# Issuing three small DRAM round-trip transfers from GpSimd in place of SyncE in a two-layer cross-attention kernel

**Profile.** How to read it: one execution, slowest core, us unless ns; L and a number is a source line. 1 busy time by engine, 2 the same in 40 slices (tenths; PEclk the granted TensorE clock), 3 DMA queues, 4 the chain that set the end, 5 groups by cost and what they waited for, 6 DMA issues and landing times.

```text
span 1467.1 us, 16794 instructions
## 1 busy us (share of the span) xinstructions
PE 1356.3 (92%) x5600; PEld 521.5 (36%) x5600; DVE 909.6 (62%) x1062; ACT 918.5 (63%) x1298; POOL 166.6 (11%) x124
## 2 busy tenths in 40 slices
PE   3899799999989999999999999999999999989965
PEld 1333233433334343333334333333433333333332
DVE  4765565666656666766666666666666666666332
ACT  2266477575656757666676756667575666757742
POOL 5102011110101101010111101011010101000000
PEclk8799899999999999999999999999999999999986
DMA  8544546464563645445464644647454464722120
GB/s 212 146 111 136 111 138 142 121 132 125 141 120 128 154 134 127 130 137 123 142 153 124 134 119 133 128 133 155 128 129 128 132 129 118 151 86 78 50 82 15
DMA packets 111382, 183.83 MB, mean 125 GB/s; under 512 B 19488, under 2 KB 24624, under 8 KB 111168
## 3 DMA queue, kind: packets, MB, share of 16 engines
q1 hardware_dynamic: 82880, 131.36, 37.7%
q10 hardware_dynamic: 28416, 51.39, 11.9%
HBM read 121.84 MB, written 60.85 MB: 125 GB/s over the span
## 4 chain that ended last, share of the span: by engine, by line
PE 78%; DMA 11%; ACT 5%; DVE 3%; issue 2%; SPq 1%; POOL 0%; ACTq 0%; DVEq 0%; POOLq 0%
PE att L566 30%; PE spare L452 10%; PE ring L539 10%; PE spare L473 9%; PE ring L553 9%; DMA shift<-neg_max 6%; PE spare L479 5%; PE ring L490 2%; DMA q_stack<-shift 2%; PE spare L515 2%; ACT probs L615 1%; DVE row_max L906 1%; ACT probs L732 1%; DMA inv_dram<-dens 1%; SPq L302 1%
## 5 line engine op out<-in xcount | busy, mean ns | idle before, releaser
L906 DVE TENSOR_REDUCE row_max<-ring 128x2 f32<-128x1024 f32 x512 | 611.4, 1221 | 302.5 <-PE ring L553 298.7
L615 ACT ACTIVATE probs<-ring 128x1024 f32<-128x1024 f32 x512 | 505.9, 1022 | 141.2 <-PE ring L539 140.6
L566 PE MATMUL att<-probs,values 128*33 128x512 f32 x2048 | 514.8, 613 | 0.4
L539 PE MATMUL ring<-q_stack,k_stack 51*128 51x512 f32 x1024 | 229.9, 447 | 44.2 <-DMA q_stack<-shift 38.6
L553 PE MATMUL ring<-k_stack,q_stack 49*128 49x512 f32 x1024 | 231.8, 450 | 19.0 <-DMA q_stack<-parts_q 11.3
L566 PEld LDWEIGHTS att<-probs,values 128*33 128x33 f32 x2048 | 92.8, 110 | 233.4 <-issue 226.7
L539 PEld LDWEIGHTS ring<-q_stack,k_stack 51*128 51x128 f32 x1024 | 97.6, 187 | 171.1 <-DVE row_max L906 79.1
L553 PEld LDWEIGHTS ring<-k_stack,q_stack 49*128 49x128 f32 x1024 | 99.3, 190 | 126.7 <-issue 84.4
L479 PE MATMUL spare<-probs2T,values 128*128 128x512 f32 x256 | 127.7, 624 | 4.0 <-issue 2.3
L806 POOL TENSOR_TENSOR split_k<-split_k 128x512 fp32r<-128x512 f32 x32 | 40.7, 1273 | 659.4 <-ACT split_k L700 659.4
L691 ACT ACTIVATE raw<-att 128x512 f32<-128x512 f32 x128 | 77.5, 605 | 9.7 <-PE att L566 9.5
(11 more groups left out here) (78 smaller groups left out, 988.8 us busy)
## 6 DMA issues: line engine op xcount, KB each, us to landing
k_stack<-parts_k SPq DMA_DIRECT2D x192, 128.0 KB, 5.6
q_stack<-parts_q SPq DMA_DIRECT2D x192, 128.0 KB, 5.0
moments_dram<-raw SPq DMA_DIRECT2D x256, 66.0 KB
xs<-x_dram ACTq DMA_DIRECT2D x32, 512.0 KB, 4.9
parts_k<-split_k SPq DMA_DIRECT2D x32, 512.0 KB, 3.2
parts_q<-split_q SPq DMA_DIRECT2D x32, 512.0 KB, 4.4
ctx_v<-ctx_dram ACTq DMA_DIRECT2D x32, 512.0 KB, 4.2
ctx_k<-ctx_dram ACTq DMA_DIRECT2D x16, 512.0 KB, 3.6
```

The source lines that it names most:

```text
L539: last = nc.tensor.matmul(ps[:, a, :], k_stack[p][rows, h, kb * P:kb * P + P], q_stack[p][rows, h, :], start=True, stop=True)
L566: last = nc.tensor.matmul(att[STRIP * a:STRIP * a + COLS, :], values[p][:, kb, HALF * a + h, :], probs[h % 2][:, kb, a, :], start=(kb == 0 ...
L615: nc.scalar.activation(probs[h % 2][:, kb, :, :], slot("st", b, t), ACT.Exp, scale=SCALE).then_inc(exp_done.sem, 1)
L906: nc.vector.reduce_max(row_max[:, t // 16, :, t % 16], slot("mx", d, t), axis=AX.X).then_inc(max_done.sem, 2)
```

**Old kernel.**

- time, median of 3 runs: 1470.92 us (1466.69 to 1482.29)
- profiled execution: 1468.88 us, span 1467.1 us
- mean granted clock of TensorE: 0.955
- busy: TensorE, ScalarE, VectorE, GpSimd: 92%, 63%, 62%, 11% of the span
- chain that ended last, by engine: TensorE 78%, DMA 11%, ScalarE 5%, VectorE 3%
- chain, the DMA part by line: shift<-neg_max 6%, q_stack<-shift 2%, inv_dram<-dens 1%
- DMA queues, share of 16 engines: SyncE's 37.7% (131.36 MB), ScalarE's 11.9% (51.39 MB)

**Reference program.**

```python
# layer 0, for x (16, 256, 512) and context kv (16, 256, 512)
q, k, v = Wq x + bq, Wk kv + bk, Wv kv + bv          # split into 16 heads of 16
attn = softmax(q * scale @ k, axis=-1)               # (16, 16, 512, 512)
mean = attn @ v
ex2  = attn @ (v * v)
std  = sqrt(relu(ex2 - mean * mean))
x = (masked_instance_norm(x, mask) * std + mean) * mask
# layer 1
q, k, v = Wq1 x + bq1, Wk1 kv + bk1, Wv1 kv + bv1    # q, k of size 32
x = v @ softmax(q @ k, axis=2)^T + x
```

**Change tried.** Three functions move from SyncE's program to GpSimd's, with the same transfers, waits and blocks; within a block they stand ahead of GpSimd's own operations. SyncE keeps all other transfers.

```diff
         @block.sync
-            def store_shift(d, p, half): ...
-            def load_shift(d, p, half): ...
-            def store_inverses(d): ...
             def body(b, p):
                 for m in range(BLOCKS):
-                    for half in range(2):
-                        when = AT[f"load shift {half}"]
-                        d = due(b, m, when)
-                        if d is not None:
-                            load_shift(d, parity(p, when), half)
-                    for half in range(2):
-                        when = AT[f"store shift {half}"]
-                        d = due(b, m, when)
-                        if d is not None:
-                            store_shift(d, parity(p, when), half)
                     d = due(b, m, AT["load inv"])
                     if d is not None:
                         spread_inverses(d)
-                    d = due(b, m, AT["store inv"])
-                    if d is not None:
-                        store_inverses(d)
...
         @block.gpsimd
+            def store_shift(d, p, half):
+                pool.wait_ge(*neg2.after(d, half + 1))
+                pool.sem_inc(turns, 1)
+                pool.wait_ge(*shift_out[half].after(d, 0))
+                pool.dma_start(shift_dram[half][p].rearrange("s r i -> r s i"), neg_max[:, :, :].bitcast(fp32))\
+                    .then_inc(shift_out[half].sem, 16)
+
+            def load_shift(d, p, half):
+                pool.wait_ge(*shift_out[half].after(d, 16))
+                pool.sem_inc(turns, 1)
+                pool.wait_ge(*shift_in[half].after(d, 0))
+                for a in range(2):
+                    src = shift_dram[half][p][:, 16 * a:16 * a + 16, :]
+                    pool.dma_start(q_stack[p][STRIP * a + ROW_MAX:STRIP * a + ROWS, 4 * half:4 * half + 4, :].bitcast(fp32),
+                                 src.rearrange("s (h q) i -> s h (q i)", q=KB)).then_inc(shift_in[half].sem, 16)
+
+            def store_inverses(d):
+
+                pool.wait_ge(*inv_made.after(d, 1))
+                pool.sem_inc(turns, 1)
+                pool.wait_ge(*inv_in.after(d, 0))
+                pool.dma_start(inv_dram.rearrange("h (c t) -> (h c) t", t=HEADS * T // P), dens[:, :])\
+                    .then_inc(inv_out.sem, 16)
+
             def body(b, p):
                 for t in range(BLOCKS):
                     if b == FIRST and t == BLOCKS - 1:
                         pool.wait_ge(*rest_made[0].after(0, 2))
                         ones_rows(1)
                         pool.wait_ge(consts, CONSTS[1])
+                    for half in range(2):
+                        when = AT[f"load shift {half}"]
+                        ...
+                            load_shift(d, parity(p, when), half)
+                    for half in range(2):
+                        when = AT[f"store shift {half}"]
+                        ...
+                            store_shift(d, parity(p, when), half)
+                    d = due(b, t, AT["store inv"])
+                    if d is not None:
+                        store_inverses(d)
                     when = AT["v^2"]
```

More of the change, by code:

```diff
@@ L304, in load_stack @@
                         .then_inc(stack_in[half].sem, 16)
[L306 to L320, removed]
             def store_parts(n, d, p):
@@ L357, in gather @@
                         .then_inc(into.sem, 16)
[L359 to L365, removed]
             def spread_inverses(d):
@@ L815, in body @@
                         pool.wait_ge(consts, CONSTS[1])
+                    for half in range(2):
+                        when = AT[f"load shift {half}"]
+                        d = due(b, t, when)
+                        if d is not None:
+                            load_shift(d, parity(p, when), half)
+                    for half in range(2):
+                        when = AT[f"store shift {half}"]
+                        d = due(b, t, when)
+                        if d is not None:
+                            store_shift(d, parity(p, when), half)
+                    d = due(b, t, AT["store inv"])
+                    if d is not None:
+                        store_inverses(d)
                     when = AT["v^2"]
```

**After the run.** Run time went up by 3.4%.

The changed kernel takes 1520.36 us (1517.15 to 1522.44) against 1468.81 us of the kernel before on the same chip: ratio 1.0336, 95% interval 1.0261 to 1.041. It is slower, by 51.6 us.

What follows compares the result with a forecast made beforehand. TensorE was taken to bound the kernel, losing time waiting for row maxima before the scores. 1470.9 us, less 20 at the second half, plus 8 at the first, gave about 1459; predicted 1460 us, 1434 to 1494.

Steps and rivals of the forecast that it cites:

- the place: TensorE's wait for row maxima before the scores, at a batch's second half: 38.6 us in 15 waits.
- the store was to be freed by leaving the queue of the stack and inverse loads: Second half: store 2.6 us instead of 5.78; with loads 6.6 us instead of 8.1, some 20 us saved over the waits.
- GpSimd's own price: A transfer issued by GpSimd costs 1 us above the uncongested ones, an estimate.
- the first half was to be 0.5 us late behind the second query remainder: First half's load behind GpSimd's query remainder: 3.56 us remain, two loads take about 4, costing about 8 us over 16 batches.
- the inverses were to arrive sooner: Inverses leave SyncE's queue, so VectorE's 54.6 us wait for their spread shrinks; not TensorE time by itself.
- The way to the other side: Issuing on GpSimd costs 2 us per transfer, not 1: about 1500 us; slower by over 1% had chance 0.24.
- 1.5 us in 15 waits: At 2 us per transfer, the second half's store and loads take about 9.6 us, 1.5 us more than before.
- 2.5 us in 16: At 2 us per transfer, the first half's load comes 2.5 us late.

**Why the prediction was wrong.**

The prediction was 1460 us (1434 to 1494), mildly faster; the change made the kernel slower, 1520.36 us against 1468.81 us.

- **Right: the place.** It took TensorE's wait for the row maxima of the second half as what the change acts on. That wait went from 38.6 to 71.0 us (about 80 us with two waits that the profile puts down to VectorE though the rows landed at the same moment), and TensorE's idle time before the scores from 44.2 to 85.5 us.
- **Failed: the store was to be freed by leaving the queue of the stack and inverse loads.** It was given 2.6 us at the second half, the first half's 1.6 us and 1 us for GpSimd. GpSimd's store did take 2.62 us at the first half, but 5.51 us in the median at the second, against 6.31 us on SyncE's queue. There the inverses are being spread over the partitions. On SyncE's queue the store landed 0.52 us after that spread in the median; with the row maxima alone on GpSimd it landed 0.81 us after it, and took 5.99 us. So another queue doesn't bring the store ahead of the spread. No run moves the spread away from the store, so that it is the spread which holds it up is read from these landings and not tested. The Trainium skill's page "DMA: Bandwidth & Descriptors", section "Issuing engines are not separate DMA queues", says that transfers of all issuing engines run on the same 16 DMA engines and interleave; the 5.51 us agree.
- **Failed, and the main cause: what SyncE does with the time it gets was left out.** SyncE's wait for the landed store had a second effect: the moments and three stack loads of 128 KB could not start before the row-maxima loads. With the wait gone the first stack load started 0.56 us ahead of them in the median, and the row-maxima loads took 4.08 us from the second issue in place of 2.04 us. With SyncE made to wait for the landing of these loads, and everything still issued by GpSimd, they took 2.23 us and the kernel was 1.07% slower (0.67 to 1.47%) in place of 3.36%. So about 2.3 points, some 34 us, are the lost order. With every transfer on SyncE and the row-maxima loads issued behind two stack loads, they took 3.49 us, so company slows them without GpSimd too.
- **About right: GpSimd's own price.** It was put at 1 us for each transfer. From the event to the issue it is 0.62 us in place of 0.10 us for the store and 0.57 in place of 0.09 us for the loads, and 0.51 in place of 0.29 us between the two loads: 1.22 us more for an item's second half, of which the shorter store gives some back. The store's shortest landing is 1.85 us in place of 1.45 us. The 1.1 to 1.5% that remain with the order restored, with the inverses on either engine, fit that. The Trainium skill's page "Advanced Engine Details and Errata", section "DGE: Hardware vs Software", gives about 1 us to the first byte for GpSimd's descriptors and 600 ns for the hardware's; the 0.40 us between the shortest landings agree with the 0.4 us between these figures, though no row here shows the first byte itself.
- **Left out: the clock.** The forecast counted waits alone. TensorE's granted clock stood at the lower of its two levels (1.2 GHz) for 194.3 us of the span in place of 133.3 us, and TensorE was busy 11.9 us longer with the same matmuls, beside 41.3 us more idle time before the scores.
- **Failed without harm: the first half was to be 0.5 us late behind the second query remainder.** The order came as described; this is the changed kernel's timeline there:

```profile
755.80 0.62 POOL L777 DMA_DIRECT2D shift<-neg_max  x1 [2.41 <-DVE neg_max L865]
...
760.93 1.27 POOL L769 TENSOR_TENSOR split_q<-split_q 128x512 fp32r<-128x512 f32 x1 [4.51 <-ACT split_q L663]
762.14 1.01 POOL L786 DMA_DIRECT2D q_stack<-shift  x2
...
765.76 0.51 PE L502 MATMUL ring<-q_stack,k_stack 51*128 51x512 f32 x2
```

  The loads went out 3.7 us after the store had landed, but landed 2.37 us after the second issue, at about 765.0, and the scores began at 765.76 without a wait on them. Only the first item of the run waited there (7.34 us in place of 1.50 us).
- **Failed without much effect: the inverses were to arrive sooner.** Their store still took 9.42 us to land (10.14 before) and their spread 13.5 us in place of 9.15 us. Moved alone they changed the time by 0.29% (-0.08 to 0.67%). In the changed kernel the two long waits for a row maximum that their spread causes ended 0.14 us after the shift rows had landed, so they added next to nothing. With the row maxima moved alone the kernel is 2.53% slower (1.91 to 3.15%) and with all three 3.36% (2.61 to 4.1%); these intervals overlap. Why the spread slows down stays open: giving SyncE back its wait for the split maxima left it at 13.08 us. In the four kernels with the inverses' store on GpSimd the spread took 13.0 to 13.5 us and was issued 0.61 us behind the stack load before it, in the median; in the kernel before and the two that moved the row maxima alone it took 8.8 to 9.2 us and was issued 3.9 to 4.3 us behind. No run changes that distance alone.
- The way to the other side that it named, twice the price on GpSimd, was not the one that came; that its time (1500 us) lay on the right side is luck. Its terms were also added up too low: 1.5 us in 15 waits and 2.5 us in 16 are 62 us, not 50 us at most.

**What to carry to other kernels.**

A wait in a queue's program is also a brake on everything behind it. Before a small transfer is moved to another engine, list what the old engine will issue sooner and whether that meets the small transfer on the DMA engines; if it does, let the old engine wait all the same: one added wait here, for the landing of the small loads, took back two thirds of the loss. A short landing seen at one place is no price for another: the same store landed in 1.47 us at one half and in 6.31 us at the other, and a queue of its own took off only 0.8 us.

**What the runs showed of the hardware.**

For the row-maxima loads, the DMA share of all queues goes with the time to landing. Stretches of 4 us with the row-maxima loads, the changed kernel (us, busy of each engine, granted clock, DMA share, GB/s):

```profile
713.00:717.00 4.00, 2.62 (x8) 0.86 (x6) 1.59 (x3) 1.54 (x3) 1.02 (x2) 1.00 0.63 187
717.00:721.00 4.00, 0.53 (x2) 0.53 (x4) 2.63 (x3) 0.80 (x1) 0.00 (x0) 0.70 0.40 48
```

and the kernel before:

```profile
769.00:773.00 4.00, 2.82 (x10) 0.86 (x6) 2.41 (x4) 2.55 (x4) 0.00 (x0) 1.00 0.23 67
773.00:777.00 4.00, 3.53 (x10) 1.36 (x11) 4.00 (x6) 1.02 (x1) 0.00 (x0) 0.63 0.54 109
```

The loads were issued at a DMA share of 0.63 in place of 0.23, 187 in place of 67 GB/s. For the store the share tells little: in the kernel before it was 0.44 while the first half's store was under way (1.47 us) and 0.50 for the second half's (6.31 us), in the median.

In both kernels the granted clock fell here at TensorE's wait or just behind it. In the changed kernel TensorE waited from 715.62 to 720.48 us, and from 718.63 us on it was granted half the clock (1.2 GHz); before, it waited from 771.82 to 773.47 us, and the clock was halved from 774.04 us on. Two score matmuls took 0.80 us at the lower level (720.48) and 0.50 us at the higher (773.47).
